# Expert routing as an eight-group pipeline with running counts, and the experts' output product with tokens on partitions

### What is the reference?

```python
x = x + 0.5 * _L0_ffn_ref(_layernorm(x), ...)       # E=32, K=2, D=256, F=1024
C = ceil(T * K / E * 1.2)                           # 308 rows for an expert
logits = xt @ gate_w + gate_b
top_w, top_i = top_k(softmax(logits), K); w = top_w / sum(top_w)
pos = running count of tokens of the same expert    # cumsum of one-hot, minus 1
xe = zeros(E, C, D).at[flat_e, pos].add(x_rep, mode='drop')
he = gelu(einsum('ecd,edf->ecf', xe, w1) + b1)
ye = einsum('ecf,efd->ecd', he, w2) + b2
y = sum over k of ye[flat_e, min(pos, C-1)] * (pos < C) * w
...
x = x + attention(...); x = x + experts again; three more blocks
```

### Which lines change?

The norm's phase goes from the mixture block; its moments and power become the first steps of routing, group by group. Routing is one pipeline over the eight groups: each engine runs its steps of different groups in turn. The counts of earlier tiles come from `before`, a running sum of the one-hot picks, which TensorE adds up over partitions in the same PSUM sum as the counts inside a tile. The scatter takes its rows straight from `xn`, which has four buffers. In the first block the input's load and statistics are in routing too. In the experts, the output product has the hidden values as the stationary operand (128, 128 and 64 tokens, the last padded) and w2 as the moving one (256 columns); it lands with tokens on partitions, so `yT`, its copies and the transposes back go.

```diff
-def moe_route(nc, tag, T, E, C, x_res, mean, rstd, cst, gate_w, gate_b, xe, gather_row, weight,
-              first):
+def moe_route(nc, tag, T, E, C, x_res, mean, rstd, stats, cst, gate_w, gate_b, xe, gather_row, weight, x_in):
...
+    SOURCES = 4
...
+        xn = [ph.sb(f"xn{r}", [P, GT, D]) for r in range(SOURCES)]
...
+            for g in range(G if first else 0):
+                sp.dma_start(x_res[:, tiles_of(g), :], x_in[:, g * GW:(g + 1) * GW, :].rearrange(
+                    "a (t p) d -> p (a t) d", p=P)).then_inc(group_loaded[g], 16)
+                if g == 0:
+                    sp.dma_start(gw[:], gate_w.rearrange("(k p) e -> p k e", p=P)).then_inc(gate_loaded, 16)
+                    sp.dma_start(gb[:], gate_b.partition_broadcast(P)).then_inc(gate_loaded, 16)
...
+        def in_turn(steps):
+            last = max(lag for lag, _ in steps)
+            for i in range(G + last):
+                for lag, step in steps:
+                    if 0 <= i - lag < G:
+                        step(i - lag)
...
+            def norm_moments_of(g):
+                ts = tiles_of(g)
+                if first:
+                    dve.wait_ge(group_loaded[g], 16)
+                    for j in range(GT):
+                        token_stats(nc, stats, x_res, GT * g + j).then_inc(stats_done, 1)
+                    dve.wait_ge(stats_done, GT * (g + 1))
+                even, odd = stats[:, ts, 1], stats[:, ts, 4]
...
+                nc.vector.scalar_tensor_tensor(out=var[:, ts], in0=mdif[:, ts], scalar=0.25, in1=m2[:, ts],
+                                               op0=ALU.mult, op1=ALU.add).then_inc(moments, 1)
+            def normalise(g):
+                dve.wait_ge(rstd_ready, g + 1)
+                if g >= SOURCES:
+                    dve.wait_ge(scattered[g % SOURCES], sw_landed(g // SOURCES - 1, 2 * GT))
                 for j in range(GT):
                     t = GT * g + j
+                    nc.vector.tensor_scalar(xn[g % SOURCES][:, j:j + 1, :], x_res[:, t:t + 1, :], mean[:, t:t + 1],
+                                            rstd[:, t:t + 1], ALU.subtract, ALU.mult).then_inc(xn_ready, 1)
+            link = chain(dve, pick_step)
+            rev = spread(cst["rev"][:], 1, GT)
+            def pick(g):
+                p = g % 2
+                if g == 0:
+                    dve.wait_ge(gate_loaded, 32)
+                    dve.wait_ge(cleared, 1)
+                dve.wait_ge(logits_in_psum, g + 1)
+                link(nc.vector.tensor_tensor(logits[:], pL[p][:], spread(gb[:], 1, GT), ALU.add))
+                for k, src in ((0, logits), (1, work2)):
+                    link(nc.vector.reduce_max(best[p][:, k, :], src[:], AX.X))
+                    link(nc.vector.tensor_tensor(equal[:], src[:], spread(best[p][:, k, :], 2, E), ALU.is_equal))
+                    link(nc.vector.tensor_tensor(work[:], equal[:], rev, ALU.mult))
+                    link(nc.vector.reduce_max(rank[p][:, k, :], work[:], AX.X))
+                    link(nc.vector.tensor_tensor(hot[p][:, k], rev, spread(rank[p][:, k, :], 2, E), ALU.is_equal))
+                    if k == 0:
+                        link(nc.vector.scalar_tensor_tensor(out=work2[:], in0=hot[p][:, 0], scalar=-1e38, in1=src[:],
+                                                            op0=ALU.mult, op1=ALU.add))
+                nc.vector.tensor_tensor(gap[p][:, 1, :], best[p][:, 1, :], best[p][:, 0, :], ALU.subtract
+                                        ).then_inc(gap_ready, 1)
+                link(nc.vector.tensor_tensor(picked[p][:], hot[p][:, 0], hot[p][:, 1], ALU.add))
+                for j in range(GT):
+                    t = GT * g + j
+                    ins = nc.vector.tensor_tensor(before[:, t + 1, :], before[:, t, :], picked[p][:, j, :], ALU.add)
+                    if j < GT - 1:
+                        link(ins)
+                ins.then_inc(picked_ready, 1)
+                dve.wait_ge(picked_ready, g + 1)
+            order = chain(dve, place_step)
+            def put(g):
+                p, ts = g % 2, tiles_of(g)
+                dve.wait_ge(ratio_ready, g + 1)
+                order(nc.vector.tensor_scalar(share[p][:, 0, :], ratio[p][:, 1, :], 1.0, None, ALU.add))
+                order(nc.vector.reciprocal(share[p][:, 0, :], share[p][:, 0, :]))
+                order(nc.vector.tensor_tensor(share[p][:, 1, :], ratio[p][:, 1, :], share[p][:, 0, :], ALU.mult))
+                dve.wait_ge(counts_in_psum, g + 1)
+                order(nc.vector.tensor_tensor(here[:], hot[p][:], spread(pC[p][:], 1, 2), ALU.mult))
+                order(nc.vector.reduce_sum(place[:], here[:], AX.X))
+                order(nc.vector.tensor_scalar(first_row[:], rank[p][:], -float(C), float(E * C), ALU.mult, ALU.add))
+                order(nc.vector.tensor_scalar(valid[:], place[:], float(C), None, ALU.is_lt))
+                order(nc.vector.tensor_tensor(row[:], place[:], first_row[:], ALU.add))
+                order(nc.vector.tensor_tensor(row[:], row[:], cst["dump"][:, :, ts], ALU.subtract))
+                order(nc.vector.tensor_tensor(row[:], row[:], valid[:], ALU.mult))
+                nc.vector.tensor_tensor(scatter_row[:, ts, :].rearrange("p t k -> p k t"), row[:],
+                                        cst["dump"][:, :, ts], ALU.add).then_inc(rows_ready, 1)
+                order(nc.vector.scalar_tensor_tensor(out=gather_row[:, ts, :].rearrange("p t k -> p k t"), in0=place[:],
+                                                     scalar=float(C - 1), in1=first_row[:], op0=ALU.min, op1=ALU.add))
+                order(nc.vector.scalar_tensor_tensor(out=weight[:, ts, :].rearrange("p t k -> p k t"), in0=share[p][:],
+                                                     scalar=0.5, in1=valid[:], op0=ALU.mult, op1=ALU.mult))
+            in_turn([(0, norm_moments_of), (1, normalise), (2, pick), (3, put)])
...
+            def copy_xnT(g):
+                act.wait_ge(xT_in_psum, g + 1)
+                if g >= 2:
+                    act.wait_ge(logits_in_psum, g - 1)
+                nc.scalar.activation(xnT[g % 2][:], pT[g % 2][:], ACT.Copy).then_inc(xnT_ready, 1)
+            def ratio_of(g):
+                act.wait_ge(gap_ready, g + 1)
+                nc.scalar.activation(ratio[g % 2][:, 1, :], gap[g % 2][:, 1, :], ACT.Exp).then_inc(ratio_ready, 1)
+            in_turn([(1, copy_xnT), (2, ratio_of)])
...
+            def counts(g):
+                pe.wait_ge(picked_ready, g + 1)
+                if g >= 2:
+                    pe.wait_ge(rows_ready, g - 1)
+                nc.tensor.matmul(pC[g % 2][:].rearrange("p t e -> p (t e)"), cst["lower"][:],
+                                 picked[g % 2][:].rearrange("p t e -> p (t e)"), start=True, stop=False)
+                nc.tensor.matmul(pC[g % 2][:].rearrange("p t e -> p (t e)"), cst["ones"][:],
+                                 before[:, GT * g:GT * (g + 1), :].rearrange("p t e -> p (t e)"), start=False, stop=True
+                                 ).then_inc(counts_in_psum, 1)
+            in_turn([(1, transposes), (2, counts), (1, logits_of)])
...
+            def power(g):
+                pool.wait_ge(moments, 7 * (g + 1))
+                nc.gpsimd.tensor_tensor(rstd[:, tiles_of(g)], var[:, tiles_of(g)], cst["neg_half"][:, tiles_of(g)],
+                                        ALU.pow).then_inc(rstd_ready, 1)
+            def scatter(g):
+                if g == 0 and first:
+                    pool.wait_ge(zeroed, 16 * ZEROINGS)
+                pool.wait_ge(rows_ready, g + 1)
+                for j in range(GT):
                     for k in range(2):
                         pool.indirect_dma_start(
+                            out=xe, out_offset=bass.IndirectOffsetOnAxis(ap=scatter_row[:, GT * g + j, k:k + 1], axis=0),
+                            in_=xn[g % SOURCES][:, j, :], in_offset=None).then_inc(scattered[g % SOURCES], 16)
+            in_turn([(0, power), (4, scatter)])
...
+    HC = math.ceil(C / 32) * 32
+    stationary = [(at_row, math.ceil(n / 32) * 32) for at_row, n in tiles]
...
-            pe.wait_ge(y_ready, after(NJ * (e - 1) - 1))
...
-            def transpose_back(e, last_of_all=False):
-                pe.wait_ge(yT_ready, after(DK * e + DK - 1))
-                pe.wait_ge(x_split, after(e if last_of_all else e + 1))
-                for j, (at_row, n) in enumerate(tiles):
-                    for m in range(DK):
-                        last = nc.tensor.transpose(y_rows[0:n, j * D + m * P:j * D + (m + 1) * P],
-                                                   yT[:, m, at_row:at_row + n], ident[:])
-                last.then_inc(yr_in_psum, 1)
...
-                for m in range(DK):
-                    pe.wait_ge(yT_ready, after(DK * (e - 1) + m))
-                    cols = slice(m * P, (m + 1) * P)
+                for j, (at_row, n) in enumerate(stationary):
+                    pe.wait_ge(y_ready, after(NJ * e + max(j - 2, -1)))
```

(160 more changed lines are left out.)

57 lines of the change are left out of this document (18 added, 39 removed).

### Where does the old version spend its time?

One profiled execution on the slowest core, in us unless ns is written; L12 is line 12 of the kernel. 1 busy time (PEld: TensorE's weight loads), 2 busy tenths in 40 slices (PEclk: granted clock), 3 DMA queues, 4 the chain that ended last, 5 costly groups with the idle time before them and its releaser, 6 DMA issues. The chain is left out here.

```text
span 3895.9 us, 61403 instructions
## 1 busy us (share of the span) xinstructions
PE 2832.5 (73%) x20431; PEld 2043.1 (52%) x20431; DVE 2735.7 (70%) x4443; ACT 1723.8 (44%) x1827; POOL 1826.7 (47%) x1040
## 2 busy tenths in 40 slices
PE   4069999807999506999970698767787787787399
PEld 4068898705666406988970498212232232232298
DVE  3368888746766336888874465668888888898565
ACT  1023333301111002333320322789999999999122
POOL 0533333360000053333336100899999999999000
PEclk7579999958988558999995599989899999899799
DMA  3245555320000024554533100003122112112300
GB/s 147 71 158 169 167 170 171 121 86 15 1 0 1 1 77 161 170 169 166 175 111 108 33 4 3 25 6 66 28 50 66 34 44 66 36 41 66 88 17 27
DMA packets 241183, 303.56 MB, mean 78 GB/s; under 512 B 99012, under 2 KB 203752, under 8 KB 234984
## 3 DMA queue, kind: packets, MB, share of 16 engines
q1 hardware_dynamic: 214972, 246.06, 21.4%
q0 software_dynamic: 19456, 53.77, 4.1%
q10 hardware_dynamic: 6576, 1.37, 0.2%
HBM read 224.57 MB, written 72.37 MB: 76 GB/s over the span
## 5 line engine op out<-in xcount | busy, mean ns | idle before, releaser
L2079 POOL TENSOR_TENSOR window_pair<-window_feat 128x1056 f32<-128x1056 f32 x512 | 1118.0, 2232 | 44.9 <-PE window_pW L1946 32.5
L2034 ACT ACTIVATE window_pair<-window_pair,tables_offset 128x2048 f32<-128x2048 f32 x512 | 996.6, 1998 | 41.2 <-POOL window_pair L2079 21.8
L1946 PE MATMUL window_pW<-window_pair,tables_reduce 128*32 128x512 f32 x4096 | 566.3, 635 | 194.7 <-ACT window_pair L2034 177.6
L2139 DVE TENSOR_TENSOR window_pair<-window_feat,window_pB 128x992 f32<-128x992 f32 x512 | 599.6, 1180 | 60.3 <-PE window_pW L1946 59.3
L73 POOL TENSOR_TENSOR moe_experts_w2l<-moe_experts_w2s,moe_experts_w2h 128x2048 fp32r<-128x2048 f32 x64 | 294.1, 4595 | 451.5 <-DVE moe_experts_w2h L68 451.5
L68 DVE CAST moe_experts_hTh<-moe_experts_h 128x308 fp32r<-128x308 f32 x512 | 310.8, 607 | 140.4 <-ACT moe_experts_h L629 140.4
L629 ACT ACTIVATE moe_experts_h<-moe_experts_pH,moe_experts_b1T 128x308 f32<-128x308 f32 x512 | 258.8, 518 | 202.1 <-PE moe_experts_pH L82 164.2
L80 PE MATMUL moe_experts_pH<-moe_experts_xTh,moe_experts_w1h 128*128 128x308 f32 x1024 | 318.0, 311 | 13.8 <-DVE moe_experts_xTl L73 13.8
L80 PE MATMUL moe_experts_pY<-moe_experts_hTh,moe_experts_w2h 128*128 128x308 f32 x1024 | 326.7, 319 | 1.9 <-DVE moe_experts_hTl L73 1.6
L81 PE MATMUL moe_experts_pY<-moe_experts_hTl,moe_experts_w2h 128*128 128x308 f32 x1024 | 319.3, 312 | 0.0
L82 PE MATMUL moe_experts_pY<-moe_experts_hTh,moe_experts_w2l 128*128 128x308 f32 x1024 | 318.5, 311 | 0.0
(11 more groups left out here) (302 smaller groups left out, 6000.4 us busy)
## 6 DMA issues: line engine op xcount, KB each, us to landing
moe_experts_w1s<-in_L_ffn_w_dram SPq DMA_DIRECT2D x64, 1024.0 KB, 4.8
moe_experts_w2s<-in_L_ffn_w_dram SPq DMA_DIRECT2D x64, 1024.0 KB, 5.4
window_wide<-window_band SPq DMA_DIRECT2D x64, 512.0 KB, 5.9
moe_experts_xr<-xe SPq DMA_DIRECT2D x64, 256.0 KB
ye<-moe_experts_yo POOLq DMA_DIRECT2D x64, 256.0 KB, 4.0
window_band<-window_prob SPq DMA_DIRECT2D x32, 512.0 KB, 5.0
xe<-moe_route_zeros SPq DMA_DIRECT2D x9, 1024.0 KB, 11.6
moe_experts_b2s<-in_L_ffn_b_dram SPq DMA_DIRECT2D x64, 128.0 KB, 3.7
```

The source lines that it names most:

```text
L1946: last = nc.tensor.matmul(pW[q * FT:(q + 1) * FT, b, :], wt["reduce"][:, k].rearrange("p two h k -> p (two h k)"), pair[st % RING][:, q, : ...
L2034: nc.scalar.activation(pair[st % RING][:], pair[st % RING][:], ACT.Gelu, bias=wt["offset"][:, st:st + 1]).then_inc(s["gelu_ready"], 1)
L2079: nc.gpsimd.tensor_tensor(pair[st % RING][:, :, DVE_TOKENS:GW], feat[p][:, :, st + 1 + DVE_TOKENS:st + 1 + GW], feat[p][:, :, W + DVE_TOKE ...
L2139: nc.vector.tensor_tensor(pair[st % RING][:, :, 0:DVE_TOKENS].rearrange("p (b q) t -> p b q t", q=HALF), feat[p][:, :, st + 1:st + 1 + DVE ...
```

### How fast was the old version?

| what | us |
|---|---|
| median of 3 runs (3901.59 to 3913.98) | 3902.91 |
| the profiled execution: its time / its span | 3897.51 / 3895.9 |
| first norm and routing, to the start of the last scatter | 0 to 206.5 |
| first hidden product of the first experts | 228.88 |
| second norm and routing, from its first operation to the start of the last scatter | 1284.23 to 1467.62 |
| one expert, between two starts of GpSimd's low part of w2 (498.95, 515.82) | 16.87 |
| stretch 400 to 600 us: PE busy / DVE busy / granted clock | 184.35 / 172.01 / 0.97 |
| zero writes of `xe`, 9 of 1 MB: first issue / median from issue to landing | 31.60 / 11.6 |

### Faster or slower?

Faster: a run takes 3.8% less time than it did.

The changed kernel takes 3758.26 us (median, 3757.42 to 3758.99) against 3904.31 us beside it; the ratio is 0.9622, with a 95% interval of 0.9605 to 0.9639. The profiled execution's span is 3755.8 us against 3895.9 us, 140.1 us less.

| stage | before, us | after, us | difference |
|---|---|---|---|
| first norm and routing, up to the experts' first load | 216.5 | 143.0 | -73.5 |
| first 32 experts | 565.0 | 561.9 | -3.1 |
| combine and linear attention | 502.8 | 501.5 | -1.2 |
| second norm and routing | 193.3 | 125.9 | -67.4 |
| second 32 experts | 564.5 | 561.2 | -3.3 |

A forecast was written before the change was run, and what follows sets the result against it. Routing was taken as serial before, and TensorE as nearly the limit in an expert. From 3903 us, 73 and 66 us for the routings and 0 for the experts gave 3764, with unseen waits 3770 us, range 3715 to 3830.

The forecast's parts named there:

- a prologue of 126 us and 80 us of scatters: First routing before the change: first scatter leaves at 126.5 us, last at 206.5 us, so 80 us of issue follow.
- 73 us had been forecast: First routing: end expected near 137 us instead of 210, 73 us less.
- 66 us had been forecast: Second routing: filling, eight groups and a landing, some 118 us in all, 66 us less.
- 11 us of VectorE's work for a group: New routing: some 31 small chained VectorE operations a group, near 11 us, against 10.2 us for eight scatters.
- the filling: Second routing: about 28 us before the eight groups run at their pace, scatters starting after about one group.
- the zero writes of the experts' input: First routing: input and zero writes, 14.3 MB, finish near 46 us and hold the first scatter.
- 1.54 us of idle: Each expert: TensorE's idle before the x transposes, 1.54 us, disappears as they no longer wait for y rows.
- 0.8 us of back transposes: Each expert: about 0.8 us of back transposes on TensorE disappear.
- an output product that gets longer: Each expert: 48 products of 6.9 us become 72 with 256 columns each, about 8.6 us if cadence follows columns.
- The rival that the cadence would stay at 0.144 us: Experts: 72 products take 10.3 us, 2.4 us more an expert with the third-tile wait, about 3918 us; slower 0.03.
- The third tile's wait for VectorE: Each expert: third row tile waits until VectorE cuts the next w1 and x and adds the first tile; unpriced.
- the 6 us added for unseen waits: Whole kernel: a little added to the sum of 3764 us for unseen waits, giving 3770 us.

### Why was the prediction right?

The kernel got faster by 3.8% (3904.3 to 3758.3 us, ratio 0.9622, interval 0.9605 to 0.9639), and 3770 us had been predicted, in a range of 3715 to 3830. The main cause is the routing, and in it the overlap: the 64 scatters of about 1.27 us, some 80 us of GpSimd's time, now run while VectorE still selects experts for later groups. With the new routing alone, beside the old experts, the kernel took 3765.2 us; with the new routing but every scatter held until all groups were placed it took 3871.1 us, 113 us more than the changed kernel.

- **The scatters leave the serial chain.** The prediction laid out a prologue of 126 us and 80 us of scatters, and put the scatters beside the selection. In the trace after, the first scatter leaves at 45.3 us instead of 126.5, and the first routing ends 73.5 us earlier; 73 us had been forecast. The second routing is 67.4 us shorter; 66 us had been forecast. Holding the scatters gave back 58.4 us and 56.4 us of the two. The other 26 us stay gained when the scatters are held. What went away besides are the norm's own phase and the passes over all 32 tiles; no run separates them.
- **What limits the pipeline.** The reckoning had 11 us of VectorE's work for a group against 10.2 us for its eight scatters. In the second routing 64 scatters went out in 86 us (1236.96 to 1323.2 us), 10.8 us for a group. The length came out as forecast, but the two engines are nearly matched, and it is GpSimd that is the later one: its 64 scatters at 1.27 us are 82 us, three powers of 1.2 us lie between them (not in the reckoning), and it waited only 2.0 us for VectorE. VectorE needed 10.27 us for a group in the run with all scatters held; in the changed kernel it waited 6.7 us for scatters to free a buffer and had placed the last rows 17.0 us before the last scatter left. So a faster selection alone would bring little behind the filling. A faster scatter could bring at most some 24 us, by an estimate from two rows: the last scatter leaves 115.8 us after the stage's first operation, and the last rows are placed 91.4 us after it where VectorE waits for no scatter. Neither was tried. In the first routing the zero writes of the experts' input end last before the first scatter, at about 45 us, as forecast (46 us).
- **The experts gain nearly nothing.** The prediction set 1.54 us of idle and 0.8 us of back transposes that go against an output product that gets longer, 16.8 to 16.9 us an expert against 16.87. Measured: 16.76 us. On TensorE's own timeline this is a cancellation: in one expert of either trace the way from the hidden product to the output product shrank from 9.98 to 7.54 us, and the output product grew from 6.90 to 9.40 us. With the new experts alone, beside the old routing, the kernel took 3890.6 us, ratio 0.9977 (0.9966 to 0.9989).
- **The pace of an expert before was not TensorE's.** The prediction took TensorE to be nearly the limit. In the trace before, each expert but the first of a stage takes 16.86 to 16.89 us, whether TensorE waits 1.5 us in it or not. That is the length of a chain of two other engines: GpSimd's low part of w2 takes 4.59 us, a VectorE cast that had to wait for it ends 0.18 us later, VectorE then works 12.0 us without a pause, and its last cut starts GpSimd's next low part. TensorE's 1.54 us of idle came out of this chain. After the change TensorE's own work sets the pace, so it is partly luck that the forecast of no gain held: two different limits lie 0.1 us apart. This is read from the traces; no run shortened that chain alone.
- **Why the output product grew.** With the hidden values stationary, 308 tokens are three row tiles, and each streams the 256 columns of w2: 3 x 256 = 768 columns for each of the 24 pairs of a hidden slice and a split product, where before they were 2 x 308 = 616. The cadence follows the streamed columns: 0.141 us for 308, 0.119 us for 256, at a granted clock of 1.00. The rival that the cadence would stay at 0.144 us whatever the columns did not come true. The third tile holds only 52 useful tokens but its 24 products cost 0.117 us each, nearly those of a full tile. The Trainium skill, TensorE: Matmul & The Clock Gate, section Back-to-back issue gap, gives N/2.4 + 2.5 ns for N columns at the higher clock as the gap of an isolated product, 109 and 131 ns here; the products here run in a stream, and the trace agrees on the slope and lies 10 ns above at both sizes.
- **The term that was off.** The third tile's wait for VectorE was named, but not priced on its own; the terms that were priced (16.87 - 1.54 - 0.8 + 1.7) leave some 0.6 us for it in the forecast of 16.8 to 16.9 us. It cost 7.4 us in 18 experts, 0.41 us each. In the trace it alternates: where ScalarE first reloads its activation table (1.28 us), the first cast of hidden values ends 0.36 us later, TensorE waits some 0.58 us instead of 0.25, and the expert takes 16.94 us instead of 16.58. With the first y tile taken before the low part of the next w1 and the next x are cut, the wait was gone, TensorE was busy 299.2 us of 300, and the kernel took 3737.3 us, 21 us less. The predicted 3770 us were 12 us too many. Between the two traces the routings gave 141 us where 139 had been forecast, the expert stages 6 us where none had been counted, the 6 us added for unseen waits did not come, and the rest of the program took 7 us back. These traces lie 140 us apart and the medians 146; the remaining 6 us are within the spread of the kernel before (3892.8 to 3914.0 us).
- **What stays open.** The code behind the second experts' stage is the same in both kernels and took 8.4 us longer in the trace after (1862.3 against 1853.8 us). From a fixed copy in the window attention to the end of the span it took 1462.3 us before, 1462.8 with the new routing alone, 1463.7 with the new experts alone, 1467.1 in the changed kernel with its scatters held, and 1470.6 in the changed kernel and in the one that takes y earlier. These are one execution each, and nothing run here tells why they differ.

### What carries over to other kernels?

When a slow engine's queue of small transfers stands behind a phase that computes all their addresses, cut the phase into groups with running counts: the gain is about the shorter of the two, less the filling (here 56 and 58 us of 80), and holding the transfers back alone shows how much of a measured gain is that overlap. When a matmul is turned round, count the streamed columns with the ragged last tile at its full price, here 768 against 616, before counting the transposes and copies that go. And look at where in the other engine's order a small read of PSUM stands: moving one 0.42 us operation ahead of two of 2.29 and 0.79 us gave 21 us, more than the 6 us that the whole new product had given in the two expert stages. An engine that idles a little in every round need not be the limit: look for a chain of other engines whose sum is the length of the round, as the 16.88 us here.

### What did the runs show of the hardware?

VectorE's cast of a 128x308 piece, 0.31 us alone, ends only when GpSimd's subtraction of 128x2048 ends, if it starts while that runs. Timeline of the kernel before:

```profile
498.95 4.59 POOL L73 TENSOR_TENSOR moe_experts_w2l<-moe_experts_w2s,moe_experts_w2h 128x2048 fp32r<-128x2048 f32 x1 [6.41 <-DVE moe_experts_w2h L68]
501.52 2.20 DVE L68 CAST moe_experts_hTh<-moe_experts_h 128x308 fp32r<-128x308 f32 x1 [2.65 <-ACT moe_experts_h L629]
504.15 0.31 DVE L68 CAST moe_experts_hTh<-moe_experts_h 128x308 fp32r<-128x308 f32 x1
...
514.52 1.22 DVE L68 CAST moe_experts_w2h<-moe_experts_w2s 128x2048 fp32r<-128x2048 f32 x1
515.82 4.60 POOL L73 TENSOR_TENSOR moe_experts_w2l<-moe_experts_w2s,moe_experts_w2h 128x2048 fp32r<-128x2048 f32 x1 [6.42 <-DVE moe_experts_w2h L68]
```

and of the run that takes y earlier (the GpSimd operation there starts at 403.34 us and takes 4.62 us):

```profile
405.67 2.47 DVE L68 CAST moe_experts_hTh<-moe_experts_h 128x308 fp32r<-128x308 f32 x1 [2.08 <-ACT moe_experts_h L639]
408.90 0.30 DVE L68 CAST moe_experts_hTh<-moe_experts_h 128x308 fp32r<-128x308 f32 x1
```

The cast took 2.20 us and 2.47 us; it ended at 503.72 and 408.14 us, both times 0.18 us after GpSimd's operation did. In the stretch from 300 to 600 us of the five traces other than that of the held scatters, 72 such casts start while that GpSimd operation runs, and each ends 0.17 to 0.19 us after it, having taken 0.66 to 3.59 us. In the changed kernel GpSimd's operation starts earlier against the hidden product, and the mean of all casts of this form in the stretch from 300 to 600 us fell from 602 to 378 ns. In the kernel before the delay lay in the chain that set the pace: VectorE works without a pause from the end of the held cast, 503.72, to the end of the cut at 514.52, and that cut starts GpSimd's next operation at 515.82. In the kernel that takes y earlier it cost nothing, since TensorE is busy 299.24 us of 300 there. The Trainium skill, SBUF — State Buffer, section Who interferes with whom, says that a cast in VectorE's two-port mode and a GpSimd operation exclude each other for a whole instruction; the trace agrees, and the delay was set by where the GpSimd operation began. The same page of the Trainium skill, section SBUF: two separate sides, says that such VectorE operations also keep GpSimd from writing the descriptors of its DMAs. No run here tests that, because the trace does not tell which of the routing's VectorE operations use that mode. What it shows is that beside some 30 VectorE operations a group the scatters were hardly held up: most took 0.96 or 0.97 us as before, and the others up to 1.09 us, apart from the very first (1.22 us, and 1.28 before).
